# The second half's product of column one-hots and low weights is computed by GpSimd

**Trace summary.** How to read it: one execution, slowest core, us unless ns; L and a number is a source line. 1 busy time by engine, 2 the same in 40 slices (tenths; PEclk the granted TensorE clock), 3 DMA queues, 4 the chain that set the end, 5 groups by cost and what they waited for, 6 DMA issues and landing times.

```text
span 146.9 us, 3059 instructions; the slowest of 8 cores (144.1 to 146.9 us)
## 1 busy us (share of the span) xinstructions
PE 113.6 (77%) x990; PEld 85.8 (58%) x990; DVE 118.5 (81%) x636; ACT 75.4 (51%) x152; POOL 75.4 (51%) x145
## 2 busy tenths in 40 slices
PE   0889779957999989989799999936000895969983
PEld 0876346717874938667689944406000895845982
DVE  0788888997689596987468389999999999899570
ACT  4018971723867661926610314780998020999511
POOL 3235896699979979379819058564100531100000
PEclk9999999996899999999999758995555555796589
DMA  4999990000000000000000000000000000000101
GB/s 124 199 320 310 304 348 9 0 4 2 2 0 0 4 0 0 0 2 0 0 4 0 0 2 0 0 0 2 0 0 0 7 4 4 0 0 0 40 4 36
DMA packets 2175, 6.37 MB, mean 43 GB/s; under 512 B 240, under 2 KB 624, under 8 KB 1776
## 3 DMA queue, kind: packets, MB, share of 16 engines
q1 hardware_dynamic: 2016, 6.11, 13.9%
q10 hardware_dynamic: 144, 0.07, 0.2%
HBM read 5.92 MB, written 0.26 MB: 42 GB/s over the span
## 4 chain that ended last, share of the span: by engine, by line
DVE 41%; PE 28%; POOL 20%; ACT 4%; issue 3%; DMA 2%; DVEq 0%; POOLq 0%; ACTq 0%
DVE bidx L1037 7%; POOL rs L718 6%; POOL pin L749 4%; DVE eprod L1071 4%; DVE best L1030 3%; DVE posu L1052 3%; DVE X L1101 3%; POOL nm L716 3%; POOL gcos L756 3%; DVE rot L932 2%; DMA small<-small_w 2%; PE low_bank L327 2%; PE pair_bank L291 2%; PE pair_bank L292 2%; PE low_bank L503 2%
## 5 line engine op out<-in xcount | busy, mean ns | idle before, releaser
L718 POOL TENSOR_TENSOR rs<-ve,half_pow 128x4 f32<-128x4 f32 (+1 forms) x16 | 16.8, 1051 | 0.0
L536 ACT ACTIVATE xn<-x_sb,sh,rs 128x128 f32<-128x128 f32 x28 | 11.6, 484 | 9.7 <-POOL sh L719 9.0
L458 PE MATMUL pair_bank<-Yw,X 128*128 128x16 f16 x128 | 7.1, 175 | 11.4 <-DVE X L1101 11.4
L526 ACT ACTIVATE xn<-x_sb,sh,rs 128x128 f32<-128x128 f32 x28 | 11.6, 485 | 8.1 <-DVE sh L880 7.9
L948 DVE TENSOR_TENSOR_SCAN state<-decay,pin 128x512 f32<-128x512 f32 x8 | 9.8, 1225 | 5.6 <-POOL pin L749 5.3
L458 PEld LDWEIGHTS pair_bank<-Yw,X 128*128 128x128 f16 x128 | 7.0, 104 | 11.8 <-DVE X L1101 11.7
L327 PEld LDWEIGHTS low_bank<-xn 128*128 128x128 f32 x64 | 8.2, 196 | 9.1 <-ACT xn L536 8.0
L304 PE MATMUL out_bank<-scan_sb,gcos 128*128 128x128 f32 x60 | 12.2, 285 | 1.6 <-POOL gcos L756 1.6
L892 DVE BATCH_NORM_STATS2 st<-x_sb 128x6 f32<-128x128 f32 x60 | 12.9, 278 | 0.2
L756 POOL TENSOR_TENSOR gcos<-state,table 128x512 f32<-128x512 f32 x8 | 10.7, 1333 | 4.5 <-DVE state L948 4.5
L327 PE MATMUL low_bank<-xn 128*128 128x129 f32 x64 | 9.4, 292 | 4.5 <-ACT xn L536 3.7
(11 more groups left out here) (216 smaller groups left out, 330.3 us busy)
## 6 DMA issues: line engine op xcount, KB each, us to landing
x_sb<-x SPq DMA_DIRECT2D x8, 256.0 KB, 7.0
key_sb<-key_w SPq DMA_DIRECT2D x1, 1296.0 KB, 11.5
wq_sb<-query_w SPq DMA_DIRECT2D x1, 1024.0 KB, 13.9
expert_sb<-expert_w SPq DMA_DIRECT2D x1, 1024.0 KB, 16.0
scan_sb<-scan_w SPq DMA_DIRECT2D x1, 320.0 KB, 6.2
out_dram<-bias SPq DMA_DIRECT2D x2, 128.0 KB, 1.8
small<-small_w ACTq DMA_DIRECT2D x1, 65.0 KB, 3.6
```

The source lines that it names most:

```text
L458: pe.matmul(o, hot(m, t), Yw[:, m, t, 0, :], start=True, stop=False)
L526: ins = act.activation(xn1[:, g % 2, c * P:(c + 1) * P], tile(g, c), ACT.Identity, scale=rs1[:, g, c:c + 1], bias=sh1[:, g, c:c + 1])
L718: chain.wait(chain.done(pool.tensor_tensor(rs[:, g, c], ve[:, g, c], half_pow[:, c], ALU.pow)))
```

**Starting point.**

- median of 3 runs: 149.06 us
- the profiled execution's own time: 148.82 us
- span of its slowest core (core 6): 146.9 us
- VectorE busy: 118.5 us (81%)
- TensorE busy: 113.6 us (77%)
- ScalarE busy: 75.4 us (51%)
- GpSimd busy: 75.4 us (51%)
- chain that ended last: VectorE 41%, TensorE 28%, GpSimd 20%, ScalarE 4%

**Computes.**

```python
x = x + scan_layer(layernorm(x))          # complex decay scan over 512 tokens
q = batchnorm(layernorm(x) @ w_q)         # moments over all 8 x 512 tokens
sim = einsum('pbnhd,hkpd->pbnhk', q, keys)          # 8 heads, 2 x 32 keys
sx, ix = top_k(sim[0], 8); sy, iy = top_k(sim[1], 8)
all_scores = sx[..., :, None] + sy[..., None, :]
all_indices = ix[..., :, None] * 32 + iy[..., None, :]
scores, pk = top_k(all_scores, 8); indices = all_indices[pk]
h = gelu(einsum('bnd,bnhkd->bnhk', x, down_embed[indices]))
out = einsum('bnhk,bnhkd->bnd', softmax(scores) * h, up_embed[indices])
x = x + out
```

**Patch.** The second half's product of `Y` with the low weights `wlo` is issued on GpSimd, behind its last instruction. The one-hots count up a semaphore of their own, `hot_done`, that both engines wait for, and GpSimd's product counts up `low_weighted`, which TensorE waits for ahead of the second half's expert-weight products. The first half is computed as before. No shapes, types or amounts of work are changed.

```diff
@@ tensor engine, second half
                 for n in range(2):
+                    if n == 0:
+                        pe.wait_ge(low_weighted, 1)
                     pe.wait_ge(built, 2 + n)
                     pe.wait_ge(act_rows, 2 + n)
@@ gpsimd, at the end of its program
                 low_parts(1)
+                pool.wait_ge(hot_done, 2)
+                pool.wait_ge(low_done, 2)
+                Yc = Yw[:, 1, :, :, :].rearrange("p t h (i j) -> p h t i j", j=CC)
+                pool.tensor_tensor(Yc[:, 1], Y[:, :, :, :], wlo[:, 1, :, :].unsqueeze(2).to_broadcast([P, P, CS, CC]), ALU.mult).then_inc(low_weighted, 1)
@@ vector engine
                     for i in range(CS):
                         ins = dve.tensor_scalar(Y[:, :, i, :], colid[:, m, :, :], float(CC * i), None, ALU.is_equal)
-                    return chain.done(ins)
-
-                def column_weights(m, hots):
-
-                    chain.wait(hots)
+                    ins.then_inc(hot_done, 1)
+
+                def column_weights(m):
+
+                    dve.wait_ge(hot_done, m + 1)
                     dve.wait_ge(slot_split, m + 1)
                     shape = [P, P, CS, CC]
                     Yc = Yw[:, m, :, :, :].rearrange("p t h (i j) -> p h t i j", j=CC)
                     dve.tensor_tensor(Yc[:, 0], Y[:, :, :, :], whi[:, m, :, :].unsqueeze(2).to_broadcast(shape), ALU.mult)
-                    dve.wait_ge(low_done, m + 1)
-                    dve.tensor_tensor(Yc[:, 1], Y[:, :, :, :], wlo[:, m, :, :].unsqueeze(2).to_broadcast(shape), ALU.mult)
+                    if m == 0:
+                        dve.wait_ge(low_done, m + 1)
+                        dve.tensor_tensor(Yc[:, 1], Y[:, :, :, :], wlo[:, m, :, :].unsqueeze(2).to_broadcast(shape), ALU.mult)
...
-                column_weights(0, columns(0))
+                columns(0)
+                column_weights(0)
...
-                column_weights(1, columns(1))
+                columns(1)
+                column_weights(1)
                 rows(1)
```

More of the change, by code:

```diff
@@ L246, in build @@
         act_rows = sem("act_rows")
+        hot_done, low_weighted = sem("hot_done"), sem("low_weighted")
         row_step = sem("row_step")
```

**Outcome.** Slower: a run takes 2.0% more time than it did.

The changed kernel takes 151.81 us, the median of 4 runs (151.66 to 152.46), against 149.06 us. The ratio to the kernel before is 1.0202, with a 95% interval of 1.0138 to 1.0266: 2.0% slower, and slower at both ends of the interval. The changed kernel itself was not run again there, so its 151.81 us stands beside the experiments' times only to within such differences (the kernel before: 149.06 us here, 148.27 us there).

What follows compares the result with a forecast made beforehand. The prediction took VectorE's chain to bound the last 20 us: held 4.4 us by GpSimd's product and relieved of 1.1, it ends 3.3 us later, so 149.06 + 3.3 gives 152.3 us, range 150.6 to 155.2.

Steps and rivals of the forecast that it cites:

- VectorE's chain sets the end of the stage: Last 20 us: VectorE's one-hots and weight products set the order, and TensorE's expert-weight products begin only then, at 134.56.
- GpSimd's idle time there is not free: Second half: the long GpSimd product makes VectorE's next instruction wait, so VectorE loses 4.4 us and saves 1.1.
- the sign: Subtraction of column numbers: 0.24 us in the first half, 0.76 us in the second beside GpSimd's difference, so the engines contend.
- the order of the two products doesn't matter: Second half: whether the high product or the first row one-hot waits for GpSimd, the sum is the same, 3.3 us later.
- GpSimd's product costs 4.4 us: The moved 128x2048 low product on GpSimd, taken as 4.4 us from scaled rows giving 4.2 and 5.4 us.
- nothing is added behind the `X` instructions: After the row one-hots: all behind them comes 3.3 us later, with no further loss in the sum.
- kept out until the `X` instructions are done, at 154.7 us: Alternative: GpSimd's product waits for all 26 row instructions and ends near 140, a loss of some 5.6 us.
- block nobody, at 148.0 us: Strongest way to the other side: GpSimd's product doesn't block VectorE, ends by 133.5, and TensorE starts up to 1.1 us sooner.
- 1.1 us would be saved where nothing is held up: Second half: without the low product on VectorE and without blocking, TensorE's expert-weight products start up to 1.1 us sooner.

**Why the prediction was right, and which terms were off.**

The main cause of the 2.0% is that VectorE and GpSimd took turns: while GpSimd's product ran, VectorE's next instruction stood still, for longer than the product that was taken off it had lasted. One `X` instruction of VectorE took 3768 ns where its median is 283 ns, and the 26 of them took 8.82 us instead of 5.34. With a GpSimd product added to the kernel before, for whose result nobody waited, the kernel took 152.04 and 153.43 us instead of 148.27; the instruction that was held was then VectorE's own low product, 4.70 us instead of 1.22. The wait of TensorE for GpSimd, which the change adds, played no part: the product ended at 133.79, and TensorE was at its warm-up products until 136.9.

*That VectorE's chain sets the end of the stage, and that GpSimd's idle time there is not free.* Right. The kernel before already showed the sign: a 128x128 subtraction took 0.24 us in one half and 0.76 us beside a GpSimd instruction of 0.67 us. That row was only half a microsecond longer than its twin; a 3.7 us instruction costs accordingly. The eight cores of the kernel before bear the sign out: on four the subtraction took 0.76 us and GpSimd's instruction 0.67, and on the other four it was 0.24 and 0.76 us, with VectorE's next instructions 0.34 us longer (1.57 instead of 1.23).

The Trainium skill, page "SBUF — State Buffer", section "Who interferes with whom", says that VectorE and GpSimd share a pair of SBUF ports as an exclusive lock, which whoever issues first holds for the whole instruction. By it two kinds of VectorE instruction contend: one with two SBUF inputs against a GpSimd instruction that reads SBUF, and one with a single input if it runs in a mode that uses both ports, as `tensor_scalar` can. The traces agree for two inputs: the low product was held for 3.5 us (4.70 - 1.22), and the high product held GpSimd for 1.0 us (4.71 - 3.67). The one-input `X` instruction was held for 3.5 us too; that it ran in such a mode is not shown. The runs show the turns, and that they are taken at these ports rests on the page.

*That the order of the two products doesn't matter.* Right, as far as the runs can tell. With VectorE made to wait for GpSimd ahead of the high product, the kernel took 151.29 and 152.61 us, on both sides of the 151.81 us of the free order. In the traces the forced order cost some 0.2 to 0.4 us, with the handing over from one engine to the other in it.

*That GpSimd's product costs 4.4 us.* This term was mis-sized: alone it took 3.67 us, 1.8 ns for each of 2048 elements of a partition. The estimate scaled up 128x512 and 128x256 products in proportion (4.2 and 5.4 us). That multiplies whatever part of them doesn't grow with size, and both read f32 where this product reads f16; which of the two made the difference is not shown. The delay of VectorE was therefore forecast as 4.4 - 1.1 = 3.3 us and was 3.48 - 1.14 = 2.3 us; the last warm-up product ended 2.38 us later (136.94 against 134.56), and the last gelu multiplication 2.17 us later (144.47 against 142.30), of which 0.13 us had arisen before.

*That nothing is added behind the `X` instructions.* This was missed, and it made the other error look small. From the last gelu multiplication to the last ScalarE instruction's start it was 144.44 - 142.30 = 2.14 us before and 147.00 - 144.47 = 2.53 us after, 0.4 us more. The up projection came in a different phase of TensorE's clock. TensorE's stretches after, with the granted clock behind the busy times:

```profile
140.00:141.90 1.90, 1.90 (x73) 1.90 (x71) 0.86 (x2) 0.60 (x2) 0.00 (x0) 0.85 0.00 0
141.90:144.40 2.50, 2.50 (x13) 2.50 (x14) 2.43 (x4) 0.57 (x1) 0.00 (x0) 0.50 0.04 7
144.40:147.10 2.70, 2.56 (x21) 2.37 (x20) 0.07 (x1) 0.10 (x1) 0.00 (x0) 0.93 0.00 0
```

The first 16 of the 32 up products ran at 0.50 here and at 0.86 before, so TensorE was not through with them when the last block came. Together 2.2 + 0.4 = 2.6 us, which is the difference of the spans (149.5 - 146.9). The forecast was 152.3 us and the time 151.81. That it came so close is partly luck: 1.0 us too much for VectorE's delay (3.3 against 2.3) was offset in part by the 0.4 us behind it that the sum had at nothing. The 0.4 us isn't the same on every core: from the last gelu multiplication to the last ScalarE instruction all eight cores took 2.14 or 2.15 us before, and after it was 2.14 to 2.79 us, over 2.5 on three of them, the slowest among these.

*That GpSimd might be kept out until the `X` instructions are done, at 154.7 us, or block nobody, at 148.0 us.* Neither happened. GpSimd's product had its turn right behind the high product and ended at 133.79, and the first `X` instruction was held until then. The first of the two figures was also added up wrongly: 131.37 - 1.14 + 5.34 + 4.4 gives 140.0, which is 5.4 us behind 134.56 and not 5.6.

*That 1.1 us would be saved where nothing is held up.* Too much, though it decided nothing here. With the low product left out of the second half altogether, the kernel was no faster (ratio 1.0014, interval 0.9984 to 1.0044). ScalarE's three blocks of rows of `X` were complete only 0.14 us before the products started, and so these started only 0.1 to 0.5 us earlier, by core. Four of the eight cores of the kernel before had ended the last gelu multiplication as early as all eight did without the product, and on the slowest core the up projection at the low clock gave 0.36 of 0.59 us back. So even a GpSimd that held up nobody would have had next to nothing to win here: the best outcome of this change was about the old time.

**What to carry to other kernels.**

For elementwise products and comparisons like these, an idle GpSimd is no free helper of VectorE: charge VectorE with the full length of GpSimd's instruction, and look in the trace for a VectorE instruction that is longer beside GpSimd than its twins elsewhere. Here 1.14 us of VectorE's work became 3.67 us of GpSimd's, and VectorE paid for it. Before taking work off the engine with the longest chain, look at which engine finishes next; on the slowest core ScalarE's rows of `X` were complete at 133.74, 0.6 us before TensorE's products began at 134.36.

**What the runs showed of the hardware.**

- GpSimd's 128x2048 f16 product with a broadcast input took 3.67 us alone, three times VectorE's 1.22 us; a half-size one took 2.97 us, of which some 1.0 us was the wait for VectorE's high product, as the whole one's 4.71 us has 1.04 of it.
- The Trainium skill, page "GPSIMD Engine Reference", section "Elementwise — side-by-side cycle accounting", has 4497 ns for a `tensor_tensor` add with N = 2048 in fp32. Here a product in f16 with a broadcast input took 3670 ns, so the two don't test each other.
- The hold is seen in both directions. In the changed kernel GpSimd's instruction, issued 0.05 us behind VectorE's high product, took 4.71 us instead of 3.67, and VectorE's next one was then held for 3.5 us. Who came first ran at full speed (1.23 us, as ever). In the kernel before, the eight cores differ in who came first at the same small pair of instructions, VectorE on four and GpSimd on four.
- The recorded length of an instruction includes the time for which it is held, on either engine: it counts as busy, and a busy share can't tell held time from work.
- TensorE's granted clock decided whether 0.4 us were lost at the end: 0.86 in the first half of the up projection before, 0.50 both after and with the low product left out. In the changed kernel TensorE had been busy all through the 1.9 us ahead of the fall, at 0.85; in the kernel before it had been at 0.50 through 134.5 to 139.6 and rose in the up projection. What sets the moment was not tried.
